# Two graph aggregations as float32r products in high and low parts

## The diff under test

- Layer 0's aggregations become three float32r products each: low x high, high x high and high x low. ScalarE writes the high parts where it wrote the full copies. VectorE gets three new steps for each pair, `f_trans_lo`, `f_sup2_lo` and `f_agg1_lo`. The two logit columns of `SUP2` are copied apart from the rest.
- The bias rows of layers 2 and 3 come by two DMAs that repeat a row over all partitions; one bias product is left.
- Two of the idle matmuls at the start are left out (the first group of 12 stays, and two of four single ones).
- The order of every engine's program and the banks of the accumulators are laid out anew. The first lines of TensorE's program are shown; the rest is of the same kind.

```diff
-        trans_T = sb("trans_T", [P, G, N])
-        sup2 = sb("sup2", [P, G, EXT])
-        agg1 = sb("agg1", [P, G, D])
+        trans_hi, trans_lo = sb("trans_hi", [P, G, N], f32r), sb("trans_lo", [P, G, N], f32r)
+        sup2_hi, sup2_lo = sb("sup2_hi", [P, G, D], f32r), sb("sup2_lo", [P, G, D], f32r)
+        sup2_logits = sb("sup2_logits", [P, G, 2])
+        agg1_hi, agg1_lo = sb("agg1_hi", [P, G, D], f32r), sb("agg1_lo", [P, G, D], f32r)
...
             def load_bias_rows():
                 sp.dma_start(bk_rows[:, :], l0_bk).then_inc(sem["b_in"], 16)
-                sp.dma_start(b3_row, l2_b3.rearrange("(a n) -> a n", a=1)).then_inc(sem["b_in"], 16)
-                sp.dma_start(bout_row, l3_bout.rearrange("(a n) -> a n", a=1)).then_inc(sem["b_in"], 16)
+
+            def load_row_biases():
+                sp.dma_start(b3_bc, l2_b3.rearrange("(a n) -> a n", a=1).broadcast_to([P, D])).then_inc(sem["row_biases"], 16)
+                sp.dma_start(bout_bc, l3_bout.rearrange("(a n) -> a n", a=1).broadcast_to([P, D])).then_inc(sem["row_biases"], 16)
...
             def f_sup2(n):
                 again(act, "AGG1", n, 1)
+                act.wait_ge(*upto("SUP2", n))
+                for g in range(G):
+                    last = copy(sup2_hi[:, g, :], bank_of("SUP2", n, g)[:, 0:D])
+                last.then_inc(sem["sup2"], 1)
+
+            def f_sup2_logits(n):
+                again(act, "COL_LOGITS0", n, 1)
                 again(act, "row_logit", n, 1)
                 act.wait_ge(*upto("SUP2", n))
                 for g in range(G):
-                    last = copy(sup2[:, g, :], bank_of("SUP2", n, g)[:, 0:EXT])
-                last.then_inc(sem["sup2"], 1)
+                    last = copy(sup2_logits[:, g, :], bank_of("SUP2", n, g)[:, D:EXT])
+                last.then_inc(sem["sup2_logits"], 1)
...
-                copy(trans_T[:, :, :], bank("TRANS_T", n)[:, 0:G * N]).then_inc(sem["trans_T"], 1)
+                copy(trans_hi[:, :, :], bank("TRANS_T", n)[:, 0:G * N]).then_inc(sem["trans_T"], 1)
...
-                copy(agg1[:, :, :], bank("AGG1", n)).then_inc(sem["agg1"], 1)
+                copy(agg1_hi[:, :, :], bank("AGG1", n)).then_inc(sem["agg1"], 1)
...
+            def f_sup2_lo(n):
+                again(dve, "AGG1", n, 1)
+                dve.wait_ge(sem["sup2"], 2 * n - 1)
+                for g in range(G):
+                    last = dve.tensor_tensor(sup2_lo[:, g, :], bank_of("SUP2", n, g)[:, 0:D], sup2_hi[:, g, :].bitcast(fp32), ALU.subtract)
+                last.then_inc(sem["sup2"], 1)
+
+            def f_trans_lo(n):
+                again(dve, "AGG0", n, 1)
+                dve.wait_ge(sem["trans_T"], 2 * n - 1)
+                dve.tensor_tensor(trans_lo[:, :, :], bank("TRANS_T", n)[:, 0:G * N].rearrange("p (g n) -> p g n", g=G),
+                                  trans_hi[:, :, :].bitcast(fp32), ALU.subtract).then_inc(sem["trans_T"], 1)
+
+            def f_agg1_lo(n):
+                again(dve, "AGG0", n, 1)
+                dve.wait_ge(sem["agg1"], 2 * n - 1)
+                dve.tensor_tensor(agg1_lo[:, :, :], pair_of("AGG1", n), agg1_hi[:, :, :].bitcast(fp32), ALU.subtract)\
+                    .then_inc(sem["agg1"], 1)
...
             def biases(**after):
                 free(after)
                 pe.wait_ge(sem["const_set"], 2)
-                pe.wait_ge(sem["b_in"], 48)
-                mm(bank_of("bias", 1, 0)[:, 0:D], ones[:, :], bk_rows[:, :])
-                mm(bank_of("bias", 1, 0)[:, D:2 * D], ones[0:1, :], b3_row)
-                mm(bank_of("bias", 1, 1)[:, 0:D], ones[0:1, :], bout_row).then_inc(sem["bias_rows"], 1)
+                pe.wait_ge(sem["b_in"], 16)
+                mm(bank("bias", 1)[:, 0:D], ones[:, :], bk_rows[:, :]).then_inc(sem["bias_rows"], 1)
...
+            def by_trans(o, g, high, low):
+                mm(o, trans_lo[:, g, :], high[:, g, :], start=False, stop=False)
+                mm(o, trans_hi[:, g, :], high[:, g, :], start=False, stop=False)
+                return mm(o, trans_hi[:, g, :], low[:, g, :], start=False)
+
             def f_agg1(n):
+                pe.wait_ge(*upto("sup2", n))
                 pe.wait_ge(*upto("trans_T", n))
                 for g in range(G):
-                    last = mm(bank("AGG1", n)[:, g * D:(g + 1) * D], trans_T[:, g, :], sup2[:, g, 0:D], start=False)
+                    last = by_trans(bank("AGG1", n)[:, g * D:(g + 1) * D], g, sup2_hi, sup2_lo)
                 last.then_inc(sem["AGG1"], 1)
 
             def f_agg0(n):
                 pe.wait_ge(*upto("agg1", n))
                 for g in range(G):
-                    last = mm(bank("AGG0", n)[:, g * D:(g + 1) * D], trans_T[:, g, :], agg1[:, g, :], start=False)
+                    last = by_trans(bank("AGG0", n)[:, g * D:(g + 1) * D], g, agg1_hi, agg1_lo)
                 last.then_inc(sem["AGG0"], 1)
...
             keep_clock(1, WARM_UP)
+            biases()
+            f_transpose0(1)
             keep_clock(2, 1)
+            keep_clock(3, 1)
+            attention0(bias_rows=1)
             attention_constant()
-            keep_clock(3, 1)
-            keep_clock(4, 1)
-            keep_clock(5, 1)
-            f_transpose0(1)
-            attention0()
             attention1()
-            biases(h0_lo=1)
             f_hop2_hi(1)
             f_hop2_lo(1)
             f_transpose0(2)
             f_logits0(1)
-            f_hop1(1, bias_rows=1)
+            f_hop1(1)
             f_hop0(1)
             f_trans_T(1)
+            f_transpose0(3)
             f_hop2_hi(2)
             f_agg1(1)
-            f_transpose0(3)
             f_hop2_lo(2)
+            f_logits0(2)
             f_agg0(1)
-            f_logits0(2)
+            f_hop2_hi(3, sup2=2)
```

More of the change, by code:

```diff
@@ L433, in _ @@
             power(0, 4)
-            distance(1)
             power(1, 2)
             power(0, 5)
+            x2_bias(1)
             power(2, 1)
             power(1, 3)
-            x2_bias(1)
             power(0, 6)
             power(2, 2)
+            x2_bias(2)
+            distance(1)
+            masks(1)
             power(3, 1)
             power(1, 4)
-            x2_bias(2)
             power(2, 3)
-            masks(1)
+            x3_bias(1)
+            power(1, 5)
             bias(1)
-            x3_bias(1)
-            distance(2)
[L450 to L456, removed]
+            power(0, 7)
+            x2_bias(3)
+            power(3, 2)
+            power(2, 4)
+            masks(2)
+            distance(2)
             bias(2)
             x2_bias(4)
[L459 to L464, removed]
+            masks(3)
             masks(4)
             power(0, 8)
+            power(1, 6)
+            distance(3)
+            x3_bias(2)
             bias(3)
+            power(3, 3)
+            distance(4)
+            power(2, 5)
+            bias(4)
+            power(1, 7)
+            x2_bias(5)
             x3_bias(3)
+            masks(5)
             power(3, 4)
[L470 to L473, removed]
+            power(2, 6)
             distance(5)
-            power(2, 6)
+            x2_bias(6)
+            bias(5)
             x3_bias(4)
@@ L714, in _ @@
             f_trans_T(2)
+            f_exp_adj(1)
+            f_sup2_logits(3)
+            high_part("g1", D)
+            f_row_logit(3)
+            f_logits1(1)
+            f_adj_hi(1)
             f_agg1(2)
-            f_logits1(1)
             f_sup2(3)
-            f_exp_adj(1)
+            high_part("g3", D)
             f_exp1(1)
-            f_row_logit(3)
             f_exp0(3)
@@ L790, in _ @@
             relu(1, 3)
-            s_exps(2, 1)
-            s_v(1)
-            s_h3(2)
-            f_neg(4)
-            f_elu(4)
-            s_sup_a(3)
-            f_h0(7)
-            s_k_01(2)
-            f_apply1(5)
-            f_adj_hi(3)
-            s_q(2)
-            f_logits1(5)
-            relu_hi(2, 3)
+            s_exps(3, 1)
+            f_apply1(5)
+            s_h3(2)
+            s_exps(0, 1)
+            s_sup_a(3)
+            f_neg(4)
+            f_h0(7)
+            s_q(2)
+            f_elu(4)
+            f_adj_hi(3)
+            s_v(1)
+            relu_hi(2, 3)
+            s_k_01(2)
+            f_sup2_logits(7)
             f_sup2(7)
@@ L806, in _ @@
             f_apply2(4)
-            f_exp1(5)
+            s_exps(0, 2)
+            s_ot(0, 1)
+            f_exp_adj(2)
             s_ot(1, 1)
-            s_ot(0, 1)
-            f_row_logit(7)
             s_exps(2, 2)
             f_zt(4)
+            f_row_logit(7)
+            s_exps(3, 2)
+            f_exp0(7)
+            f_exp_adj(3)
+            s_exps(1, 2)
+            f_logits1(5)
             s_sup_b(3)
             relu_hi(1, 4)
-            s_exps(0, 2)
-            s_exps(1, 2)
+            f_trans_T(7)
@@ L833, in _ @@
+            f_elu(5)
+            f_logits1(6)
             s_q(3)
             s_k_01(3)
-            f_apply2(5)
-            f_logits1(6)
```

(301 more changed lines are left out.)

895 lines of the change are left out of this document (385 added, 510 removed), and 38 rows, old and new, of the table BANK.

## The computation

```python
# layer 0, X = relu(layernorm(x))
Xw = X @ Wv + bv
sj = Xw @ aw[:d, 0]
si = Xw @ aw[d:, 0]
e = leaky_relu(sj[:, None, :] + si[:, :, None] + ab[0], 0.2)
alpha_matrix = A * exp(e)
transition = alpha_matrix / (sum(alpha_matrix, axis=-1) + 1e-12)
for k in range(3):
    H = H + Xk @ Wk[k] + bk[k]
    Xk = einsum('bij,bjd->bid', transition, Xk)
return relu(H)
# layer 1: masked attention over the graph, then elu
# layer 2: three times adj @ (x @ W) + b, relu after the first two
# layer 3: 8 heads of attention with adjacency and distance terms, then out @ W_out + b_out
```

## Where the time went without the edit

| | before |
|---|---|
| time, median of 3 runs (lowest to highest) | 295.33 us (293.67 to 297.35) |
| time of the profiled execution | 294.0 us |
| its span, slowest core (all cores) | 292.0 us (290.2 to 292.0) |
| TensorE matmul busy | 285.8 us (98%), 2442 instructions |
| TensorE weight load busy | 266.4 us (91%) |
| VectorE busy | 254.2 us (87%), 968 instructions |
| ScalarE busy | 198.7 us (68%), 638 instructions |
| GpSimd busy | 74.7 us (26%), 114 instructions |
| granted TensorE clock, mean, every core | 1.000 |

### One profiled run, no edit

The page is one execution under the profiler, slowest core; times in us unless marked ns, Lnnn a source line. Parts: engine busy times, 40 slices in busy tenths (PEclk is TensorE's granted clock), DMA queues, the critical chain, the costliest instruction groups (busy, mean ns, idle before and its releaser), DMA issues.

```text
span 292.0 us, 7307 instructions; the slowest of 8 cores (290.2 to 292.0 us)
## 1 busy us (share of the span) xinstructions
PE 285.8 (98%) x2442; PEld 266.4 (91%) x2442; DVE 254.2 (87%) x968; ACT 198.7 (68%) x638; POOL 74.7 (26%) x114
## 2 busy tenths in 40 slices
PE   8998999999999999999999999999999999999996
PEld 3787899999999999999999999999999899989895
DVE  2699999999999998989999889889989769648994
ACT  1388774879689757965686778676874895228571
POOL 2000112303339030207213410224123223160001
PEclk9999999999999999999999999999999999999999
DMA  6992462002003000100010000100010001010002
GB/s 132 271 299 58 128 90 53 4 0 56 0 4 70 22 1 3 37 2 18 3 38 19 2 1 2 54 2 2 2 36 2 1 3 36 2 36 3 2 1 72
DMA packets 14910, 11.48 MB, mean 39 GB/s; under 512 B 2965, under 2 KB 13978, under 8 KB 14874
## 3 DMA queue, kind: packets, MB, share of 16 engines
q1 hardware_dynamic: 14874, 11.03, 14.4%
HBM read 8.93 MB, written 2.10 MB: 38 GB/s over the span
## 4 chain that ended last, share of the span: by engine, by line
PE 84%; DMA 4%; SPq 4%; DVE 3%; ACT 3%; issue 1%; ACTq 0%
PE ps L1609 76%; PE ps L1922 5%; DMA adj_ji<-adj_t 4%; PE ps L1623 2%; ACT area_a L681 2%; SPq L268 2%; PE ps L1751 1%; SPq L290 1%; SPq L286 1%; PE ps L1770 1%; DVE stats L968 0%; DVE product L1082 0%; PE ps L1729 0%; DVE wout_lo L1015 0%; DVE ps L1176 0%
## 5 line engine op out<-in xcount | busy, mean ns | idle before, releaser
L372 POOL TENSOR_TENSOR rstd<-veps,expo 128x2 f32<-128x2 f32 x32 | 23.2, 725 | 123.8 <-DVE veps L976 123.7
L681 ACT ACTIVATE area_a<-ps,row_max 128x128 f32<-128x128 f32 x128 | 45.3, 399 | 6.1 <-DVE row_max L1176 6.0
L1176 DVE CUSTOM_DVE_ANT_0 ps<-penalty,ps 128x128 f32<-128x128 f32 x128 | 32.8, 321 | 2.0 <-PE ps L1609 1.9
L681 ACT ACTIVATION_READ_ACCUMULATOR area_a<-ps,row_max 128x1 f32 x128 | 30.7, 240 | 0.0
L414 POOL TENSOR_TENSOR x_biased<-x,bias_rows 128x256 f32<-128x256 f32 x16 | 11.8, 756 | 66.9 <-DVE x L1207 62.4
L968 DVE BATCH_NORM_STATS2 stats<-x 128x6 f32<-128x256 f32 x64 | 23.8, 413 | 5.4 <-DMA x<-x 5.4
L1609 PE MATMUL ps<-k_lo,h_hi 128*128 128x256 f32 (+1 forms) x96 | 26.3, 286 | 0.1
L1609 PE MATMUL ps<-k_hi,h_hi 128*128 128x256 f32 (+1 forms) x96 | 25.7, 280 | 0.0
L1609 PE MATMUL ps<-k_hi,h_lo 128*128 128x256 f32 (+1 forms) x96 | 24.6, 296 | 0.0
L1186 DVE TENSOR_TENSOR area_a<-area_a,inv_exps 128x512 f32<-128x512 f32 x32 | 22.3, 711 | 0.2
L1193 DVE TENSOR_TENSOR area_b<-ps,bias_T 128x512 f32<-128x512 f32 x32 | 21.2, 683 | 1.0 <-PE ps L1922 1.0
(11 more groups left out here) (175 smaller groups left out, 963.4 us busy)
## 6 DMA issues: line engine op xcount, KB each, us to landing
x<-x SPq DMA_DIRECT2D x8, 256.0 KB, 3.5
out_x<-x SPq DMA_DIRECT2D x7, 256.0 KB, 2.1
area_a<-l_wqkv SPq DMA_DIRECT2D x3, 512.0 KB, 8.0
adj_ij<-adj SPq DMA_DIRECT2D x8, 128.0 KB, 4.0
adj_ji<-adj_t SPq DMA_DIRECT2D x8, 128.0 KB, 3.6
area_b<-l_wk SPq DMA_DIRECT2D x3, 256.0 KB, 7.3
area_c<-l_w SPq DMA_DIRECT2D x2, 256.0 KB, 9.0
area_c<-l_wout SPq DMA_DIRECT2D x1, 512.0 KB, 12.7
```

The source lines that it names most:

```text
L372: gp.tensor_tensor(rstd[k][n % 2][:, :], veps[k][n % 2][:, :], expo[:, :], ALU.pow).then_inc(sem[f"rstd{k}"], 1)
L681: e = act.activation(half(exps, q)[:, i, :], bank(f"dots{q}", n)[:, i * N:(i + 1) * N], ACT.Exp, bias=half(row_max, q)[:, i:i + 1], scale= ...
L1176: last = dve.tensor_tensor_reduce(out=scores, in0=penalty[n % 2][:, q // 2, :], in1=scores, scale=1.0, scalar=CAP, op0=ALU.add, op1=ALU.mi ...
```

## Measured

New time over old: 1.0273, so slower.

The changed kernel takes 302.53 us (301.97 to 303.07, 4 runs) against 294.78 us for the kernel before on the same chip: the ratio is 1.0273, with a 95% interval of 1.0247 to 1.0300. It is slower by 7.8 us and lies above the predicted range. Some runs of this study showed one die at a lower clock; the ratios leave them out, while a median of times may hold one, so results are compared by their ratios here.

A forecast was written before the change was run, and what follows sets the result against it. TensorE was taken to bound the kernel where the change acts, with VectorE nearly full up to 160 us. The terms -2.7 - 0.3 + 0.5 = -2.5 us took 295.3 us to 292.8 us, range 289 to 298 us.

The forecast's parts named there:

- What bounds the kernel: From 20 to 160 us TensorE bounds, busy 138.8 of 140 us; VectorE is busy 133.7, with slack only later.
- The saving on TensorE: 32 fp32 aggregation products on a core, each 0.085 us shorter as three float32r products: 2.7 us off TensorE.
- The start: Bias products and idle matmuls removed where the first hop waits for the weights' low parts: 0.3 us saved.
- VectorE's added time: New low parts for 8 pairs of graphs, 1.9 us per pair: 15.3 us more on VectorE, to 269 of 292.
- I charge 0.5 us of new stalls of TensorE: The reordered program can move other VectorE work to where there is room, leaving 0.5 us of new TensorE stalls.
- The other side: VectorE limits up to 160 us, 11 us against 6.3 us slack: about 299 us; slower by over 2%, chance 0.13.

## Review

### Why the prediction was wrong

**The main cause.** From 20 to 60 us TensorE stands idle for 7.9 us in place of 0.8 us (core 6, full clock in both), because its inputs come late. Of the waits that the trace names there, 5.5 us are for results of VectorE and 2.2 us for copies of ScalarE. Two things bring this about. The largest part, 4.6 of 8.0 us, comes with the new order of all programs alone, before any part of the split is in. The rest comes from VectorE's new work, net of what TensorE's products give back. In the kernel before VectorE is busy for 38.9 of these 40 us and has no room: idle subtractions of the new steps' sizes, put into the unchanged order with nothing waiting for them, lengthen the kernel from 294.2 to 305.6 us (ratio 1.0388), so 13 us of VectorE work cost 11 us. The new order hides most of that, but has a price of its own. The table gives the steps in sum. The ratios are to the kernel before; each step is the difference of two kernels, turned into us with 294.5 us. The last column gives the same steps by the median span of all cores in place of the slowest core:

| what is in the kernel | ratio | step | step by the median core |
|---|---|---|---|
| new order, banks, loads, bias rows; fp32 aggregations; no new VectorE steps | 1.0156 | +4.6 us | +5.3 us |
| with the three VectorE steps, cut to 2 columns, and the waits for them | 1.0236 | +2.4 us | +0.8 us |
| with float32r products in place of fp32 | 1.0173 | -1.9 us | -1.4 us |
| with the steps at full width: the changed kernel | 1.0273 | +2.9 us | +3.4 us |

So of +8.0 us the new order makes 4.6, the short steps with the waits for them 2.4 and the length of the steps 2.9, and the products give 1.9 back. The 2.4 us are the least sure: the median core has 0.8 us for them.

**What bounds the kernel: half right.** The prediction called TensorE the bound and named VectorE as nearly full up to 160 us. TensorE's saving counts in full only while its inputs come in time, and between 20 and 60 us they did not. There TensorE's busy time fell from 39.2 to 32.1 us of 40 (core 6, full clock in both), while VectorE's stayed at 39.0.

**The saving on TensorE: right in kind, sized too large.** 2.7 us were forecast for 32 fp32 products turned into 96 float32r ones; with the steps cut to 2 columns in both kernels they bring 1.9 us (1.0236 to 1.0173, intervals that overlap a little), or 1.4 us by the median core. TensorE's busy time fell by 2.5 us on core 6, so the price of a product was about right, and not all of it reached the time.

**The start: not seen.** 0.3 us were forecast for the bias products and idle matmuls that go. TensorE did 1.0 us less work in the first 20 us of core 6 than before, but the removed work and new waits are mixed in that; no run takes the start by itself.

**VectorE's added time: right for the steps, too large for the engine.** 15.3 us by mean durations were forecast, to 269 us in all. The new steps last 14.9 us and take 13 us of the queue, since one starts before the last has ended, but VectorE's busy time rose only by 9.6 us, from 254.2 to 263.8 us.

**The step that failed: "I charge 0.5 us of new stalls of TensorE".** It rested on the thought that the reordered program can move other VectorE work to where there is room. The runs showed 9.9 us in its place: 4.6 + 2.4 + 2.9. Two things were missed. A new order has a price even before anything is added: with it alone, and with VectorE's work between 20 and 60 us down to 35.8 of 40 us, TensorE still stood idle for 6.3 us there. And a product that gets its input over other engines waits for the handing over as well, and for the place in VectorE's queue. In the changed kernel the low part of the third transition matrix stood 0.8 us in that queue after its high part was ready, and TensorE waited 0.89 us for it. The second aggregation of the same pair waited 1.64 us for the copy (0.7 us), the queue (0.2 us) and the subtraction (0.7 us). With the steps cut to 2 columns and fp32 products the kernel still took 2.4 us more than without the steps, by the slowest core. How much of that is waiting is not shown, since the short steps also add 2.0 us to VectorE's busy time.

**The other side, as the prediction gave it.** It named VectorE as the limit, with 11 us of new work against 6.3 us of slack, for a time of 299 us, and slower by over 2% got a chance of 0.13. That is part of what was measured: VectorE's load costs time, but the price of the new order, 4.6 of the 8.0 us, was not in it. So its 299 us is nearer than the forecast without having the whole reason. Its slack was averaged over 20 to 160 us, while the loss was made before 60 us, where VectorE had 1.1 us (core 6, 20 to 60 us).

**What was ruled out.** Issuing the x of pair 4 ahead of a 512 KB weight load gave 1.0247 against 1.0273, at most 0.8 us and within the noise. Putting 1.4 us of other products into TensorE's largest wait (1.64 us, for the low part between two aggregations) gave 1.0286: the wait fell to 0.24 us, and a later one for another result of VectorE, the attention logits, rose from 0.37 to 1.77 us. A lower clock is not the main cause either. In four runs of the changed kernel the 12 core spans at full clock have a mean of 298.2 us, against 291.0 us in the kernel before; 17 spans at 0.993 or 0.994 have 299.3 us, and three at 0.989 have 300.6 us.

**What stays open.** The 4.6 us of the new order are measured as one piece. Whether they come from VectorE's order, from ScalarE's or from TensorE's own is not shown; banks and bias rows are in the piece too. With the new order alone, TensorE's waits from 20 to 60 us are 3.3 us for results of VectorE and 2.9 us for copies of ScalarE, and the longest (1.65 us) goes back over VectorE to a weight's high part, for which VectorE itself had waited 1.42 us on ScalarE. No run moves one of these steps alone. Where the length of the steps costs is clearer: with only the steps of pairs 1 to 4 cut, the slowest core gave 1.0231, too near to either side, but the median of all core spans fell from 299.1 to 296.4 us, against 295.7 us with all steps cut. So the early pairs make 2.7 of 3.4 us.

### What to carry to other kernels

Read slack by stage, and in the stage where the new work lands: 6.3 us over 140 us looked like room, and there was 1.1 us in the 40 us that mattered. When two engines are both near 98% busy in a stage, a trade of time from one to the other can be decided by the one that feeds the other: here 13 us more of VectorE steps stood against 1.9 us less of TensorE. Price a reordering as well, since here it cost more than the steps it made room for. The quickest test for such a trade is idle work: put the new load on the engine that would carry it, let nobody wait for it, and see what the kernel pays before anything is rewritten.

### What the runs showed of the hardware

TensorE's clock fell for a few microseconds on some cores, which no core of the kernel before showed in its profile. On core 1 of the changed kernel TensorE was busy for 2.28 of the 4 us from 32 to 36 us; then came this stage:

```profile
36.00:40.00 4.00, 3.86 (x20) 3.69 (x20) 3.86 (x17) 2.08 (x8) 0.00 (x0) 0.57 0.14 27
```

and float32r products of 256 columns started 0.21 us apart (TensorE in order of time):

```profile
37.21 0.41 PE L1671 MATMUL ps<-k_lo,h_hi 128*128 128x256 f32 x1
37.42 0.41 PE L1671 MATMUL ps<-k_hi,h_hi 128*128 128x256 f32 x1
```

against 0.117 us at full clock in the kernel before (three in 0.35 us). The granted clock of 0.57 in this stage says that the lower of the two levels, 1.2 GHz, held for most of it. The Trainium skill, page "TensorE: Matmul & The Clock Gate", part 1, says that the throttled state is the default and that activity releases it; this trace agrees as far as it goes: the drop came behind idle time, and the clock rose again behind busy time. But from 44 to 48 us the same core was busy for only 1.79 of 4 us and kept its full clock. That core had the longest span, 300.8 us against 298.0 to 299.2 us on the others, but not by the clock alone. Ahead of the drop its VectorE had waited 1.53 us for the x of pair 4, and TensorE 1.72 us for a low part behind it, a wait that core 6 did not have. By 41.5 us core 1 was 3.0 us behind core 6, so an estimate for the clock is the rest, 1.3 us. Three other cores of that run, with a mean clock of 0.993 or 0.994, had spans of 298.4 to 298.9 us, within those of the cores at full clock. The sum of idle time does not tell when the clock falls. The new order without the new steps left all cores at 0.999 or 1.000 in its profile, though TensorE stood idle for 6.3 us between 20 and 60 us there. With the steps cut to 2 columns and float32r products it stood idle for 5.9 us there, and seven of eight cores had 0.993 or 0.994.
